# Differences of p in a buffer of their own, made in a block's sixth set, and sums of the fourth tile pair ahead of the last multiplications

### Which function is being tuned?

```python
xq = activation_quant(rms_norm(x))        # x: 8192 x 2048
g = silu(xq @ sign(W_g).T)                # W_g, W_u: 8192 x 2048
u = xq @ sign(W_u).T
p = g * u
y = p @ sign(W_d).T                       # W_d: 2048 x 8192
x = layernorm(x + y)
```

### What does the change do?

The differences go into a buffer of their own, SP3, instead of over P12. They are made in the set `8b+3` of a block, for all four j (tiles 0 to 3 of the block are complete after set `8b+1`), between two of that set's multiplications. At the block's end the first sum and SP2 of pair j = 3 are made ahead of the addition that waits for `p4`, and no longer after the last multiplication. SP3 lies where TG lay, which is used only before the first set.

```diff
+        SP3 = at("SP3", [128, 4 * 512], F16, r1 + 69632)
...
-                down_product(DR[n % 2], True, p_rows(0, 1, n),
+                down_product(DR[n % 2], True, sum_rows(SP3, n),
                              lambda j: wd_part(j, 2 * h + 1)).then_inc(pe_d7, 1)
...
             def rows_s3(b, j):
-                vector.wait_ge(v_ps1, 4 * b + S_ORDER.index(j) + 1)
-                vector.tensor_sub(p_part(j, 1), p_part(j, 0),
+                if b == 0:
+                    vector.wait_ge(s_silu, 4)
+                else:
+                    vector.wait_ge(pe_d7, NB * b)
+                vector.wait_ge(v_c12, NB * b + 2)
+                vector.tensor_sub(SP3[:, 512 * j:512 * j + 512], p_part(j, 0),
                                   p_part(j, 1)).then_inc(v_ps3, 1)
...
             def rows_sums(b, j):
                 rows_s1(b, j)
-                rows_s3(b, j)
                 rows_s2(b, j)
                 rows_s4(b, j)
...
                     times_gate(2 * pair + 1, 1, TGP[1]).then_inc(v_p22, 1)
                     if sums_of_p:
                         rows_sums((i + 2) // NB, 1)
+                        rows_s1((i + 2) // NB, 3)
+                        rows_s2((i + 2) // NB, 3)
+                    if i % NB == 3 and i // NB < LAST:
+                        for j in range(4):
+                            rows_s3(i // NB, j)
                     vector.wait_ge(pe_p4, i + 1)
...
                 if b < LAST:
-                    rows_s1(b, 3)
                     rows_s1(b, 2)
-                    rows_s3(b, 3)
-                    rows_s3(b, 2)
-                    rows_s2(b, 3)
                     rows_s2(b, 2)
                     rows_s4(b, 3)
                     rows_s4(b, 2)
```

### Where does the old version spend its time?

One profiled execution on the slowest core, in us unless ns is written; L12 is line 12 of the kernel. 1 busy time (PEld: TensorE's weight loads), 2 busy tenths in 40 slices (PEclk: granted clock), 3 DMA queues, 4 the chain that ended last, 5 costly groups with the idle time before them and its releaser, 6 DMA issues.

```text
span 1708.6 us, 25595 instructions; the slowest of 8 cores (1702.5 to 1708.6 us)
## 1 busy us (share of the span) xinstructions
PE 1662.6 (97%) x8144; PEld 768.9 (45%) x8144; DVE 870.9 (51%) x1253; ACT 819.5 (48%) x1018; POOL 753.3 (44%) x492
## 2 busy tenths in 40 slices
PE   5999999999999989999999999999999999999998
PEld 2444444444444434444444444444444444444443
DVE  2443443435886366347436535733753563374367
ACT  1443333331346634653663564466356447635633
POOL 2000000000005884776585585758658567753610
PEclk9999999999999999999999999999999999999999
DMA  9866555642248943863663475466257447626704
GB/s 297 246 198 196 179 177 188 197 150 73 65 148 211 266 125 117 254 197 100 200 220 112 143 246 166 124 210 212 97 173 234 148 124 236 208 87 193 226 28 170
DMA packets 80194, 296.42 MB, mean 173 GB/s; under 512 B 9152, under 2 KB 9280, under 8 KB 79168
## 3 DMA queue, kind: packets, MB, share of 16 engines
q1 hardware_dynamic: 77760, 285.35, 53.8%
q0 software_dynamic: 2304, 9.44, 1.7%
HBM read 286.37 MB, written 8.39 MB: 173 GB/s over the span
## 4 chain that ended last, share of the span: by engine, by line
PE 83%; DVE 6%; issue 5%; DMA 3%; POOL 2%; ACT 1%; DVEq 0%; ACTq 0%; POOLq 0%; SPq 0%
PE PS L624 37%; PE PS L711 19%; PE PS L526 6%; PE PS L524 6%; PE PS L704 3%; PE PS L532 3%; PE PS L530 3%; PE PS L569 3%; PE PS L522 2%; DMA XS<-xt 2%; DVE SP L1021 1%; DVE AM L960 1%; DVE X L936 1%; DMA STG<-fd 1%; DMA STG<-fg 1%
## 5 line engine op out<-in xcount | busy, mean ns | idle before, releaser
L1229 ACT ACTIVATE A<-STG 128x1024 fp8e4<-128x1024 f32 x252 | 265.6, 1055 | 72.9 <-PE PS L624 36.9
L1050 DVE SCALAR_TENSOR_TENSOR X<-PS,RSD,X 128x512 f32<-128x512 f32 x336 | 241.8, 748 | 111.9 <-PE PS L711 105.7
L624 PE MATMUL PS<-XQ,S 128*128 128x512 f16 x992 | 234.3, 379 | 5.9 <-POOL S L448 3.0
L624 PE MATMUL PS<-XQ,A 128*128 128x512 f16 x976 | 230.6, 379 | 0.0
L624 PE MATMUL PS<-BT,A 128*128 128x512 f16 x976 | 229.2, 379 | 0.2 <-ACT PS L1305 0.2
L448 POOL TENSOR_TENSOR S<-AQ,AQ 128x1024 fp8e4<-128x1024 fp8e4 x1 | 3.8, 3759 | 504.9 <-ACT AQ L1229 504.9
L526 PE MATMUL PS<-XB,WT 128*128 128x512 bf16 x512 | 195.0, 381 | 0.0
L524 PE MATMUL PS<-XB,WT 128*128 128x512 bf16 x512 | 195.0, 381 | 0.0
L448 POOL TENSOR_TENSOR S<-A,A 128x1024 fp8e4<-128x1024 fp8e4 x61 | 122.9, 2015 | 160.2 <-ACT A L1229 160.0
L711 PE MATMUL PS<-WD,P 128*128 128x512 fp8e4 x672 | 166.5, 380 | 7.7 <-DVE P L1026 5.8
L455 POOL TENSOR_TENSOR A<-A,A 128x1024 fp8e4<-128x1024 fp8e4 x61 | 122.3, 2005 | 81.8 <-ACT A L1229 81.4
(11 more groups left out here) (118 smaller groups left out, 2236.7 us busy)
## 6 DMA issues: line engine op xcount, KB each, us to landing
STG<-fg SPq DMA_DIRECT2D x128, 512.0 KB, 5.0
STG<-fu SPq DMA_DIRECT2D x128, 512.0 KB, 5.7
STG<-fd SPq DMA_DIRECT2D x128, 512.0 KB, 5.1
STG<-wo SPq DMA_DIRECT2D x32, 512.0 KB, 7.8
STG<-wf SPq DMA_DIRECT2D x30, 512.0 KB, 6.8
STG<-wi SPq DMA_DIRECT2D x30, 512.0 KB, 6.3
STG<-wg SPq DMA_DIRECT2D x30, 512.0 KB, 8.3
XS<-xt POOLq DMA_DIRECT2D x16, 576.0 KB, 25.5
```

Of the source, the lines that this page charges most:

```text
L624: mm = tensor.matmul(bank(into), tile(weights, c), moving[:, :, c, :], start=(first and c == 0), stop=(c == 7), skip_group_check=True)
L1050: return vector.scalar_tensor_tensor(x2_part(t, o), bank(from_bank), RSD[:, t:t + 1], x2_part(t, o), ALU.mult, ALU.add)
L1229: scalar.activation(dst, STG[load % SLOTS][:], AF.Sign, saturate=False).then_inc(s_free, 1)
```

### How fast was the old version?

| what | before |
|---|---|
| time, median of 3 runs (lowest to highest) | 1710.76 us (1708.71 to 1935.7) |
| profiled execution: its own time | 1710.12 us |
| profiled execution: span of the slowest core (of the fastest) | 1708.6 us (1702.5 us) |
| mean granted TensorE clock, both dies | 0.998 |
| PE busy | 1662.6 us, 97% |
| DVE busy | 870.9 us, 51% |
| ACT busy | 819.5 us, 48% |
| POOL busy | 753.3 us, 44% |

### What was expected?

TensorE, busy for 97% of the span, was taken to bound the kernel, so only its waits could be won. 1710.76 - 5.8 - 1.0 + 0.5 gave about 1704.5 us, range 1699 to 1711.

### Did it help?

The edit hardly moved the run time (-0.3%).

| what | before | after |
|---|---|---|
| time, median of 9 runs each (lowest to highest) | 1710.76 us (1708.71 to 1935.7) | 1706.21 us (1703.96 to 1941.15) |
| ratio to before, 95% interval | | 0.997 (0.9958 to 0.9982) |
| profiled execution: its own time | 1710.12 us | 1705.05 us |
| profiled execution: span of the slowest core (of the fastest) | 1708.6 us (1702.5 us) | 1703.5 us (1697.8 us) |
| PE busy | 1662.6 us, 97% | 1662.9 us, 98% |

The times above 1800 us belong to executions in which one die ran at a lower clock; without them the medians are 1710.45 us and 1704.82 us, and the ratio leaves them out too. The change saves 4.6 us by the medians of all nine, 5.6 us by these two, 5.1 us by the ratio and 3 to 7 us by its interval.

What follows compares the result with a forecast made beforehand.

Steps and rivals of the forecast that it cites:

- The main cause: Seven block ends: the first difference product's waits for the fourth difference of p, 0.7 to 1.0 us each, go; 5.8 us.
- Of the single wait of 2.0 us for the addition I count 1 us: Last product of a set: 1 us of its wait goes, since a difference that stood ahead of the addition is gone.
- I expect no new wait: Block end, product behind the first difference product: its sums come two short operations after the last multiplication instead of six.
- The sixth set: Each block: four added differences start the addition about 1 us late; the copy is free or nearly so.
- I take back 0.5 us: Allowance for the four differences added in each block's sixth set, ahead of the addition: 0.5 us lost.
- The rival that was priced at 1718 us: Sixth set: two GpSimd operations stall the differences, 2 us lost in each of seven blocks; no chance of its own given.

Runs made afterwards that it cites:

- the buffer alone: The change with the first sum and SP2 of pair 3 put back behind the last multiplications: 1704.38, 1705.32 and 1706.32 us, ratio to the kernel before 0.9947.

### Why the prediction came out near, and where it missed

The forecast was 1704.5 us, 6.3 us less than before, as the sum of 5.8 us of waits, 1.0 us of one other wait and 0.5 us given back. Measured were 1706.21 us, inside the stated range, and a ratio of 0.997 (0.9958 to 0.9982), which is 5.1 us less. The mechanism that carries the sum was right. That the total came so near is in part luck, since misses on both sides cancel. The first block end was to give 1.9 us (0.9 us of the 5.8, and the 1.0 us) and gave none: on average over the eight cores it took 60.9 us before and 61.0 us after. The six later ones were to give 4.4 us (the rest of the 5.8, less 0.5) and gave 5.15 us.

**The main cause, right.** At each of seven block ends VectorE was behind its work, and TensorE's first difference product (of the differences P11 - P12 with the down weights) had to wait until four operations stood done behind the last multiplication. With the differences in a buffer of their own, made two sets earlier, this wait is gone (5.8 us in total before, none after). With only that part of the change, the stretch from one block end to the next fell from 146.14 to 145.20 us in all six cases (the fifth from 146.35); with the whole change four of the six reached 145.20 us and two 145.44 and 145.43 us. With only the other part, the sums moved ahead, it rose to 146.86 us and the kernel became 0.37% slower (ratio 1.0037, interval 1.0022 to 1.0051).

**The size of that term, too small.** 5.8 us is idle time as the profile lists it, 0.78 to 0.99 us per block. The product came 0.95 to 1.16 us late, 7.0 us in the seven blocks of the core that was read, since a product's listed time of 1.03 us overlaps the next, which can start after 0.86 us. On three other cores the same listed waits add up to 6.5 us and the delay to 7.6 us.

**"Of the single wait of 2.0 us for the addition I count 1 us", wrong.** This is TensorE's wait ahead of the last product (`p3`) of the set that ends the first block, for an addition of VectorE. It fell by 0.27 us, from 2.04 to 1.77 us. The difference that was taken out had lasted 2.04 us because it stood beside a GpSimd operation; once it was gone, the next f16 operation stood there and lasted 2.05 us instead of 0.41. An operation removed from such a place is worth its undisturbed 0.42 us or less.

**"I expect no new wait", right for the product it was said of, but a wait beside it grew in the first block.** The prediction looked at the product behind the first difference product and left out the one ahead of it, the second down product, which needs one of the last multiplications. In the first block TensorE waits 2.23 us for it; before it was 1.89 us on four cores, and 0.21 us on the four where `p3` ran at half clock and so filled the time. With the two moved sums put back behind the multiplications the wait was 1.37 us. On six of eight cores the wait was followed by a stretch at a granted clock of 0.50, which cost 1.6 us. So the first block end (from the end of its fourth product to its last down product), which should have gained 1.07 us and more, took 61.4 us on most cores against 60.7 before. With the sums put back it took 59.2 us on all eight. From the end of the first block's fourth product to the seventh block end the whole change saved 5.1 us on average over the eight cores of one execution each (938.35 to 933.27 us); the buffer alone, on another chip, took 931.68 us, 6.7 us less than before.

**The sixth set, right in that it costs TensorE little; "I take back 0.5 us" was 0.24 us in two blocks, 0.48 us in all.** The four differences took 2.98 us instead of the 1.5 us of undisturbed ones, the addition began a microsecond late, and the copy that ends the slack was still not delayed. With the differences left out altogether, four stretches of six took the same 145.20 us as with them, and two took 0.24 us less. So the size was right, but by luck: the 0.5 us was counted for the sixth set's copy, and the loss stands at the fifth and sixth block ends, where its cause is open. The rival that was priced at 1718 us, two GpSimd operations in a row ahead of the addition and 2 us lost per block, did not come: only one stood in the way.

**What the first block still lost, shown for one of its two waits.** With one group of four GpSimd sums taken from beside the first block end, three of VectorE's f16 operations fell from between 1.13 and 1.15 us to 0.42 us each, the wait of 2.23 us was no longer listed (the product came 0.24 us late instead of 2.39 us), and the first block end took 57.6 to 57.7 us on all cores. The wait of 1.77 us stayed, as the GpSimd operations beside its sums did.

The times of the experiments were taken on other chips than the change's, where the kernel before took 1714 to 1716 us. That the buffer alone beats the whole change is therefore shown by the stretches of the traces and not by the times; the intervals of the two ratios overlap (0.9931 to 0.9964 against 0.9958 to 0.9982). Taken on one chip, the buffer alone (1704.38 to 1706.32 us) was faster than the whole change with the differences left out (1707.03 to 1708.38 us), which points the same way.

### What carries over to other kernels?

Where an engine is behind its work, the place of an operation wins nothing unless it leaves the queue: count the operations that stand ahead of what the bottleneck wants, and move work to a stretch in which that engine idles. Two operations moved ahead within the queue made the kernel slower. Measure a gain between two fixed points of the bottleneck, block by block and on each core, since idle times leave out the overlap of pipelined products, and a half clock behind a wait stands in no list of waits. Read more than one core: here the same waits add up to 5.8 us on five cores and 6.5 us on three.

### What did the runs show of the hardware?

- An f16 operation of VectorE with two inputs in SBUF (128x512) takes 0.42 us; behind the start of a GpSimd operation on 128x1024 it took up to 2.2 us, behind ones on 128x512 1.13 to 1.31 us. Each time it ended about 0.3 us after the GpSimd one (619.31 against 619.03, 1489.99 against 1489.70), so it was held up until then rather than slowed in proportion. Where VectorE's operation was the first, at the fifth block end after the change, it kept its 0.41 us and the GpSimd one took 2.24 us instead of 2.00. The page "SBUF — State Buffer" of the Trainium skill ("Who interferes with whom") states that such an instruction contends with a GpSimd instruction that reads SBUF, and calls the pair of ports that the two share an exclusive lock; these rows agree. Additions and multiplications with one input in PSUM stayed at 0.69 us beside GpSimd.
- A removed operation hands its stall to the next: 2.04 us for the difference before, 2.05 us for the next sum after.
- Behind the waits of 1.77 and 2.23 us close together, the granted clock fell to 0.50 on six cores of eight with the change, and on three of eight with the same waits where the differences were left out; behind 1.77 and 1.37 us on none of eight; behind 1.77 us alone on none of eight. Before the change it fell behind the wait of 2.04 us on four of eight. These are counts of one execution each.
- The half clock of these four cores fell on a product behind which VectorE was late anyway, and cost nothing there: the first block end took 60.7 us with it and without it.
